# Three equal pairs of PSUM banks for both kinds of attention scores, in half steps, with a new order of the work

## The chip, the cores and the metric

One core of a Trainium2 chip runs the whole program. The metric is the device time of one execution in microseconds (us), from the median of several runs. Five engines work side by side, each through an instruction stream of its own, and wait for each other by semaphores: TensorE (PE; its weight loads are shown as PEld), VectorE (DVE), ScalarE (ACT), GpSimd (POOL), and the sync engine (SP), which issues the DMAs.

## The reference

A decoder of two layers works on x of 8 x 128 x 128 (8 batches, 128 tokens, 128 features) in fp32. Its six parts each end in `x = layernorm(x + part(x))`, and the kernel calls them layers 1 to 6:

```
1  self-attention, 16 heads of 8, with a position code, its own residual and layernorm
2  cross-attention to ctx (8 x 128 x 256), 8 heads of 16, key mask as floats
3  mixture of experts: 2 shared and 16 routed (32 wide), the best 2 routed per token
4  Mamba: convolution of 4 taps, gelu, a selective scan over 128 tokens with 16 states
5  cross-attention to ctx without projections, 8 heads of 16, key mask as integers
6  mixture of experts: 8 experts, 256 wide, the best 2 per token
```

An attention is, for each batch and head, `softmax(q @ k.T / sqrt(d)) @ v`, with the maximum of each row taken off before the exponential.

## The kernel before

**Groups and steps.** The 8 batches are two groups (0 and 1) of four; a group's 512 tokens are worked on as 128 x 512 tiles. One list, `PLAN`, written out by hand, holds steps (name, layer, group, number), 213 in all. Every engine goes through the same list in the same order and does its own share of each step, so the list fixes the order of each engine's instructions, and the two groups are interleaved through it. In the list's short names a digit is a batch (layer 1) or a pair of batches (layers 2 and 5), and for layers 3, 4 and 6 a bare digit is a block of experts (`block`) or a chunk of two states of the scan (`chunk`).

**The steps of attention.** The heads lie in four quarters of 32 rows (quads), and a matmul of one quad uses 32 of TensorE's 128 rows.

- `s0a`, `s0b` (`scores`): scores of quads 0 and 1 (a), or 2 and 3 (b), of one batch, tokens of the queries on the partitions. VectorE (`maxima`, line 799) takes the negated row maxima of both banks in one reduction; after b it splits them into a high and a low part (lines 807, 808; in layer 5 also line 806).
- `m0` (`maxima_t`): TensorE transposes the maxima, VectorE (`maxima_to_rows`, line 818) spreads them into `max_t`, in one of two halves of that buffer by turns.
- `e0` (`scores_t`): transposed scores, with keys on the partitions, all four quads: matmuls of ones with `max_t` (line 470, bf16) subtract the maximum, then the keys meet the queries (line 476). ScalarE (`exponentials`, lines 1109 and 1113) writes `probs[0]` and `probs[1]`.
- `w0` (`weigh`): probabilities times values; ScalarE copies the result to `weighed_t`. `t0` (`to_tok`): TensorE transposes back, VectorE divides by the sums.
- `project`, `norm`, `second_norm`: output projection, residual sum (line 860, or 869 in layer 5), statistics, a power on GpSimd (`deviations`), and the normed `x_tok`. `keys` and `prepare` make keys, values and queries.

**The banks.** PSUM has 8 banks of 2 KB; the kernel names six slots: 0 to 3 are one bank each, 4 and 5 two banks each. `claim(s, ...)` makes TensorE wait until the last user of slot s has released it (a semaphore that the reader raises) and counts the fillings in `nth`. `scores` claims slots 0 and 1, always; `scores_t` claims slots 4 and 5, both for one step. So two halves of scores follow each other through the same two banks. Slots 0 and 1 also serve projections and routing, 4 and 5 also the blocks of layers 3 and 6 and the chunks of layer 4.

**The other layers.** `route` makes the logits and the two best experts (from line 897 on VectorE), `gate_rows` splits the gates into three bf16 parts, a block is gate and up matmuls, a silu on ScalarE, products on VectorE (`hidden`, lines 945 and 965) and the down matmul (line 588). In layer 4, `mamba_in` does the convolutions (line 651), `mamba_dt` and `mamba_ln` the step sizes, and a chunk is: B and C spread over the partitions by matmuls with rows of `sel32_b` (line 672), decays on ScalarE (line 1174), and on VectorE the drive (line 999), the scan (line 1004) and the read-out (line 1012), then sums on GpSimd. Layer 6 spreads a gate the same way (line 622). `sel32_b` (shown as `sel_b`) is made by `tables` on VectorE (line 729): a 128 x 32 matrix, each column repeated 128 times. `taps` is a product on GpSimd. The sync queue loads the taps after the last `weigh` of layer 1 and the values of layer 5 after that of layer 2.

The order before, around the places that matter below:

```
PLAN += item("s0b s1a m0 s1b e0 s2a m1 s2b w0", 1, 0) + item("s0a", 1, 1)
...
PLAN += item("mamba_dt", 4, 0) + item("gate_rows 0", 3, 1) + item("mamba_ln", 4, 0) + item("1", 3, 1)
PLAN += item("0", 4, 0) + item("2", 3, 1) + item("keys", 5, 0) + item("3", 3, 1) + item("1 2", 4, 0)
PLAN += item("4", 3, 1) + item("3 4", 4, 0) + item("project", 3, 1) + item("5", 4, 0)
...
PLAN += item("norm", 4, 0) + item("0", 4, 1) + item("prepare s0a", 5, 0) + item("1 2", 4, 1)
PLAN += item("s0b", 5, 0) + item("3", 4, 1) + item("keys", 5, 1) + item("4 5", 4, 1)
PLAN += item("s1a", 5, 0) + item("6 7", 4, 1) + item("m0 s1b", 5, 0) + item("finish", 4, 1)
```

Of the kernel before, what the change touches and what calls it, by code (L numbers as in the profile page):

```python
# [26 lines left out]
STAGE = 6  # L27

B, S, D = 8, 128, 128
NG = 2  # L30
G = B // NG
T = G * S
NQ = 4
# [33 lines left out]
def decoder(nc, packed, rows, ik_row, ik_tok, taps_row, x, ctx_t, v_ctx, out):  # L67
# [6 lines left out]
    with ExitStack() as stack:  # L74
# [18 lines left out]
        sel32_b = sb("sel32_b", [128, 32, 128], bf16)  # L93
# [36 lines left out]
        probs = [sb(f"probs{i}", [128, 2, 512]) for i in range(2)]  # L130
        weighed_t = sb("weighed_t", [128, T])
# [60 lines left out]
        nth = {}  # L192
# [13 lines left out]
        exp_ready, weighed, weighed_t_ready = sem("exp_ready"), sem("weighed"), sem("weighed_t_ready")  # L206
# [73 lines left out]
        PLAN = item("prepare s0a", 1, 0) + item("prepare", 1, 1)  # L280
        PLAN += item("s0b s1a m0 s1b e0 s2a m1 s2b w0", 1, 0) + item("s0a", 1, 1)
        PLAN += item("m2 e1 s3a t0 s3b w1", 1, 0) + item("s0b", 1, 1) + item("e2 t1", 1, 0) + item("s1a", 1, 1)
        PLAN += item("w2 m3", 1, 0) + item("s1b m0", 1, 1) + item("e3", 1, 0) + item("s2a", 1, 1)
        PLAN += item("t2 w3", 1, 0) + item("m1 s2b e0", 1, 1) + item("t3", 1, 0) + item("s3a", 1, 1)
        PLAN += item("masks", 2, 0) + item("m2 w0", 1, 1) + item("project", 1, 0) + item("e1 s3b", 1, 1)
        PLAN += item("norm", 1, 0) + item("t0 w1 e2", 1, 1) + item("second_norm", 1, 0)
        PLAN += item("keys prepare", 2, 0) + item("m3 w2", 1, 1) + item("s0a", 2, 0) + item("t1 e3", 1, 1)
        PLAN += item("s0b", 2, 0) + item("t2 w3", 1, 1) + item("s1a", 2, 0) + item("t3", 1, 1)
        PLAN += item("m0", 2, 0) + item("project", 1, 1) + item("s1b", 2, 0) + item("norm", 1, 1)
        PLAN += item("taps", 4, 0) + item("e0 m1", 2, 0) + item("second_norm", 1, 1) + item("keys", 2, 1)  # L290
        PLAN += item("w0", 2, 0) + item("prepare", 2, 1) + item("e1", 2, 0) + item("s0a", 2, 1)
        PLAN += item("t0", 2, 0) + item("s0b", 2, 1) + item("w1", 2, 0) + item("s1a", 2, 1) + item("t1", 2, 0)
        PLAN += item("tables", 3, 0) + item("m0", 2, 1) + item("project", 2, 0) + item("e0 s1b", 2, 1)
        PLAN += item("norm", 2, 0) + item("w0 m1", 2, 1) + item("route", 3, 0) + item("t0 e1 w1", 2, 1)
        PLAN += item("gate_rows 0 1 2 3 4", 3, 0) + item("t1", 2, 1) + item("finish project norm", 3, 0)
        PLAN += item("project", 2, 1) + item("mamba_in", 4, 0) + item("norm", 2, 1) + item("route", 3, 1)
        PLAN += item("mamba_dt", 4, 0) + item("gate_rows 0", 3, 1) + item("mamba_ln", 4, 0) + item("1", 3, 1)
        PLAN += item("0", 4, 0) + item("2", 3, 1) + item("keys", 5, 0) + item("3", 3, 1) + item("1 2", 4, 0)
        PLAN += item("4", 3, 1) + item("3 4", 4, 0) + item("project", 3, 1) + item("5", 4, 0)
        PLAN += item("finish", 3, 1) + item("6", 4, 0) + item("norm", 3, 1) + item("7 finish", 4, 0)  # L300
# [1102 lines left out]
```

## Time and profile before

| | |
|---|---|
| median of 3 runs | 454.19 us (454.17 to 455.37) |
| the profiled execution | 453.79 us, of which 452.0 us from the first to the last instruction |
| mean granted TensorE clock | 0.815 of full speed (full is 2.4 GHz, the other level 1.2 GHz) |

The trace is of that one execution. Busy shares are of a stretch; TensorE's matmuls are pipelined with modelled ends, so its busy time is an upper bound of its work. A granted clock of 0.75 over a stretch means half of it at each level. One fp32 matmul leaves two records.

### The profile page before, as it was taken

The numbers are of one execution on the slowest core, as the hardware profiler recorded it, in microseconds if no ns is written. First come the engines' busy times: TensorE is split into PE (matmuls) and PEld (weight loads), VectorE is DVE, ScalarE is ACT, GpSimd is POOL, SyncE is SP. The second block draws the span as 40 slices with busy tenths as digits, with TensorE's granted clock in tenths as the row PEclk, the third lists the DMA queues.
The fourth block names the chain that finished last, engine by engine and source line by source line (L and its number), as shares of the span: only waits on it lengthen the run. The fifth ranks groups of instructions, "written<-read, shape, count | busy, mean of one in ns | idle before, by whom it ended". The sixth has DMA issues, their size and how long they took to land.

```text
span 452.0 us, 4855 instructions
## 1 busy us (share of the span) xinstructions
PE 338.6 (75%) x1736; PEld 168.9 (37%) x1736; DVE 295.7 (65%) x606; ACT 148.2 (33%) x215; POOL 89.0 (20%) x77
## 2 busy tenths in 40 slices
PE   4678988978678968676437846267668999999992
PEld 2333454555455343322103321015444444434440
DVE  1565688567746563988897499997666455734534
ACT  1342244422334244564411482212405323322221
POOL 5300002205000010026464005595000000000000
PEclk9686899868885999696755955555956999999998
DMA  8910000010201000000000000000000000000001
GB/s 270 433 44 1 2 0 1 13 37 0 25 1 16 7 2 0 0 0 1 0 0 1 1 1 0 0 0 1 1 1 1 0 1 0 0 1 0 1 0 46
DMA packets 12583, 10.32 MB, mean 23 GB/s; under 512 B 8848, under 2 KB 11024, under 8 KB 12432
## 3 DMA queue, kind: packets, MB, share of 16 engines
q1 hardware_dynamic: 12560, 10.01, 6.9%
q8 instruction: 14, 0.23, 0.2%
q14 instruction: 9, 0.07, 0.1%
HBM read 9.49 MB, written 0.52 MB: 22 GB/s over the span
## 4 chain that ended last, share of the span: by engine, by line
PE 50%; DVE 30%; issue 12%; ACT 5%; POOL 1%; DMA 1%; POOLq 0%; DVEq 0%; SPq 0%; ACTq 0%
DVE k_heads L1004 7%; PE psum L450 7%; DVE neg_max L799 6%; PE psum L588 5%; PE psum L634 5%; PE psum L626 5%; PE psum L602 4%; PE psum L651 4%; DVE k_heads L999 3%; PE psum L401 3%; PE psum L476 3%; PE psum L408 3%; PE psum L499 3%; DVE x_tok L846 2%; DVE stats L834 1%
## 5 line engine op out<-in xcount | busy, mean ns | idle before, releaser
L1221 POOL TENSOR_TENSOR rstd<-var_eps,half 128x4 f32<-128x4 f32 x14 | 14.2, 1012 | 269.7 <-DVE var_eps L839 269.7
L799 DVE TENSOR_REDUCE neg_max<-psum 128x8 f32<-128x1024 f32 x32 | 39.1, 1223 | 28.3 <-PE psum L450 28.3
L672 PE MATMUL psum<-bc_parts,sel_b 96*128 96x512 bf16 x64 | 28.3, 546 | 38.6 <-DVE q_heads L1012 24.7
L1132 ACT ACTIVATE silu<-psum 128x512 f32<-128x512 f32 x42 | 25.1, 598 | 87.4 <-PE psum L634 62.6
L965 DVE TENSOR_TENSOR hidden<-silu,psum 128x512 f32<-128x512 f32 x32 | 22.0, 687 | 36.9 <-ACT silu L1132 36.9
L588 PE MATMUL psum<-hidden,pack_moe 128*128 128x512 f32 x84 | 44.0, 605 | 2.6 <-DVE hidden L945 1.4
L1004 DVE TENSOR_TENSOR_SCAN k_heads<-decay,k_heads 128x1024 f32<-128x1024 f32 x16 | 37.3, 2330 | 0.7 <-ACT decay L1174 0.2
L626 PE MATMUL psum<-x_t,pack_moe 128*128 128x512 f32 x64 | 33.0, 597 | 0.8 <-ACT probs L1113 0.8
L1174 ACT ACTIVATE decay<-att_t,neg_a 128x508 f32<-128x508 f32 x32 | 21.0, 711 | 32.7 <-DVE k_heads L1004 32.4
L1232 POOL TENSOR_TENSOR x_res<-x_res,h_tok 128x512 f32<-128x512 f32 x14 | 30.8, 2200 | 1.1
L672 PEld LDWEIGHTS psum<-bc_parts,sel_b 96*128 96x128 bf16 x64 | 4.7, 108 | 60.7 <-DVE q_heads L1012 34.3
L1229 POOL TENSOR_TENSOR h_tok<-q_heads 128x512 f32<-128x512 f32 x14 | 19.6, 1401 | 33.1 <-DVE q_heads L1012 33.0
L450 PE MATMUL psum<-k_heads,q_t 32*128 32x512 f32 x64 | 20.8, 724 | 6.6 <-DVE neg_max L799 5.2
L588 PEld LDWEIGHTS psum<-hidden,pack_moe 128*128 128x128 f32 x84 | 15.6, 193 | 24.4 <-issue 16.8
L602 PE MATMUL psum<-x_t,pack_moe 128*128 128x512 f32 x40 | 23.2, 720 | 1.1 <-DVE k_heads L999 0.5
L1109 ACT ACTIVATE probs<-psum 128x1024 f32<-128x1024 f32 x16 | 15.5, 1023 | 18.7 <-PE psum L476 18.7
L846 DVE TENSOR_SCALAR x_tok<-h_tok,mean_var,rstd 128x128 f32<-128x128 f32 x48 | 17.3, 422 | 5.7 <-POOL rstd L1221 5.6
L999 DVE TENSOR_TENSOR k_heads<-psum,x_pe 128x1024 f32<-128x1024 f32 x16 | 19.4, 1215 | 1.8 <-PE psum L672 1.7
L1012 DVE TENSOR_TENSOR q_heads<-psum,k_heads 128x1024 f32<-128x1024 f32 x16 | 19.6, 1224 | 0.5
L1074 ACT COPY weighed_t<-psum 128x512 f32<-128x512 f32 x16 | 9.4, 586 | 29.1 <-PE psum L499 26.9
L401 PE MATMUL psum<-pack_first,x_tok 128*128 128x128 f32 x40 | 7.8, 327 | 14.6 <-DVE x_tok L846 12.9
L651 PE MATMUL psum<-padded,v_space 128*128 128x512 f32 x32 | 16.6, 677 | 1.4 <-issue 0.7
(188 smaller groups left out, 623.7 us busy)
## 6 DMA issues: line engine op xcount, KB each, us to landing
pack_moe<-in_pack_moe SPq DMA_DIRECT2D x1, 3076.0 KB, 17.5
ctx_sb<-in_ctx_t SPq DMA_DIRECT2D x2, 512.0 KB, 9.3
pack_moe<-in_pack_moe SPq DMA_DIRECT2D x1, 968.0 KB, 10.2
rows_sb<-in_rows SPq DMA_DIRECT2D x1, 896.0 KB, 7.3
x_tok<-in_x SPq DMA_DIRECT2D x2, 256.0 KB, 3.4
decay<-in_ik_row SPq DMA_DIRECT2D x1, 512.0 KB, 8.3
v_space<-in_taps_row SPq DMA_DIRECT2D x1, 512.0 KB, 3.6
v_heads_x<-in_v_ctx SPq DMA_DIRECT2D x8, 64.0 KB, 3.0
```

Source lines behind the costliest of these rows:

```text
L450: last = mm(dst[s][:, i * n * S:(i + 1) * n * S], queries(layer, g)[rows, at(batch)], heads[g][rows, :, at(batch)], start=layer == 1, stop ...
L588: mm(slot[3], w[:, k * 128:(k + 1) * 128], hidden[n % 3][:, :], start=k == 0, stop=k == blocks - 1).then_inc(hidden_used, 1)
L602: last = mm(dst[:, i, :], W[name][:, k * 128:(k + 1) * 128], x_t[g][:, :], start=True, stop=True)
L626: mm(dst[:, 0, :], W["w1"][:, k * 128:(k + 1) * 128], x_t[g][:, :], start=True, stop=True)
L651: last = mm(dst.rearrange("p (b l) -> p b l", b=G), w_taps[:, s, tap, :], padded[g][:, :, tap:tap + S], start=tap == 0, stop=tap == 3)
L672: last = mm(dst[:, i, :], sel32_b[0:96, kind * NSTATE + c * NS + i, :], bc_parts[g][:, :], start=True, stop=True)
L799: v.tensor_reduce(by_quad[:, 2 * half:2 * half + 2, 0:4], psum[:, 0:2, :].rearrange("p s (j k) -> p s j k", j=4), AX, ALU.max, negate=True ...
L846: last = v.tensor_scalar(dst[g][:, b, :], h_tok[g][:, b, :], mean_var[g][:, b, 0:1], rstd[g][:, b:b + 1], ALU.subtract, ALU.mult)
L999: v.tensor_tensor(drive[g], slot[4], delta_u[g].unsqueeze(1).broadcast_to([128, NS, T]), ALU.mult).then_inc(bc_used, 1)
L1004: v.tensor_tensor_scan(state[g].rearrange("p n l -> p (n l)"), decay[c % 2][:, :, :].rearrange("p n l -> p (n l)"), drive[g].rearrange("p ...
L1132: sc.activation(silu[n % 2][:, :], slot[4 + k % 2][:, 0, :], ACT.Silu).then_inc(silu_ready, 1)
L1232: last = p.tensor_tensor(y_sum[g], y_sum[g], y_pair[g], ALU.add)
```

## The change

`scores` and `scores_t` no longer have banks of their own. There are three equal pairs of banks: slots 0 and 1 together, slot 4, and slot 5. A half of scores, and now also a half of transposed scores (`e0a`: quads 0 and 1; `e0b`: quads 2 and 3), claims the pair whose last claim is the oldest, whoever made it. `scores_t` becomes two steps of the plan, each with a filling semaphore, an exponential and a release of its own. The reader waits once for the pair where it waited for two slots. `probs` and `weighed_t` become lists, of one buffer as before (`NPROBS`, `NWEIGHED`). `maxima_to_rows` waits for the transposed scores of two batches back. `sel32_b` shrinks to 128 x 32, and the matmuls read its column with a stride of 0 as their 128 columns of weights. The plan is laid out anew.

```diff
-        sel32_b = sb("sel32_b", [128, 32, 128], bf16)
+        sel32_b = sb("sel32_b", [128, 32], bf16)
...
+        PAIRS = [(0, 1), (4,), (5,)]
+
+        def pair_at(label):
+            return (psum[:, 0:2, :], slot[4], slot[5])[paired[label]]
+
+        def pair_full(label):
+            return full[PAIRS[paired[label]][0]], nth[label]
...
+        PLAN = item("prepare", 1, 0) + item("prepare", 1, 1) + item("s0a s0b s1a m0", 1, 0)
+        PLAN += item("s0a", 1, 1) + item("s1b e0a", 1, 0) + item("s0b", 1, 1) + item("e0b m1 s2a s2b w0", 1, 0)
+        PLAN += item("m0", 1, 1) + item("e1a e1b", 1, 0) + item("s1a", 1, 1) + item("t0", 1, 0)
+        PLAN += item("s1b", 1, 1) + item("s3a s3b w1 m2", 1, 0) + item("e0a e0b s2a", 1, 1) + item("t1", 1, 0)
+        PLAN += item("w0", 1, 1) + item("m3", 1, 0) + item("tables", 3, 0) + item("e2a e2b e3a", 1, 0)
+        PLAN += item("t0", 1, 1) + item("w2", 1, 0) + item("m1", 1, 1) + item("masks", 2, 0)
+        PLAN += item("e3b", 1, 0) + item("e1a s2b", 1, 1) + item("w3 t2", 1, 0) + item("s3a e1b", 1, 1)
+        PLAN += item("t3", 1, 0) + item("s3b m2", 1, 1) + item("project", 1, 0) + item("w1 m3 e2a e2b", 1, 1)
+        PLAN += item("norm", 1, 0) + item("e3a w2 t1", 1, 1) + item("second_norm", 1, 0)
+        PLAN += item("keys prepare", 2, 0) + item("t2 e3b", 1, 1) + item("s0a s0b", 2, 0) + item("w3", 1, 1)
+        PLAN += item("s1a", 2, 0) + item("t3", 1, 1) + item("s1b m0", 2, 0) + item("project", 1, 1)
+        PLAN += item("e0a m1", 2, 0) + item("norm second_norm", 1, 1) + item("keys", 2, 1)
+        PLAN += item("e0b e1a w0", 2, 0) + item("prepare", 2, 1) + item("e1b", 2, 0) + item("s0a s0b", 2, 1)
+        PLAN += item("t0 w1", 2, 0) + item("s1a", 2, 1) + item("t1", 2, 0) + item("s1b m0", 2, 1)
+        PLAN += item("project", 2, 0) + item("e0a e0b m1 w0", 2, 1) + item("norm", 2, 0) + item("route", 3, 0)
+        PLAN += item("t0", 2, 1) + item("keys", 5, 0) + item("e1a e1b", 2, 1) + item("taps", 4, 0)
+        PLAN += item("w1", 2, 1) + item("gate_rows", 3, 0) + item("t1", 2, 1) + item("0", 3, 0)
+        PLAN += item("project", 2, 1) + item("1", 3, 0) + item("norm", 2, 1) + item("2", 3, 0)
+        PLAN += item("route", 3, 1) + item("3 4", 3, 0) + item("gate_rows", 3, 1) + item("finish", 3, 0)
+        PLAN += item("0", 3, 1) + item("project", 3, 0) + item("1", 3, 1) + item("norm", 3, 0)
+        PLAN += item("2", 3, 1) + item("mamba_in mamba_dt", 4, 0) + item("keys", 5, 1) + item("mamba_ln", 4, 0)
+        PLAN += item("3 4", 3, 1) + item("0 1", 4, 0) + item("project", 3, 1) + item("2", 4, 0)
+        PLAN += item("finish", 3, 1) + item("3 4 5 6", 4, 0) + item("norm", 3, 1) + item("7 finish", 4, 0)
         PLAN += item("mamba_in", 4, 1) + item("project", 4, 0) + item("mamba_dt mamba_ln", 4, 1)
+        PLAN += item("norm", 4, 0) + item("0 1 2 3 4 5", 4, 1) + item("prepare", 5, 0) + item("6 7", 4, 1)
+        PLAN += item("s0a s0b", 5, 0) + item("finish", 4, 1) + item("s1a m0", 5, 0)
+        PLAN += item("project norm", 4, 1) + item("e0a e0b s1b", 5, 0) + item("prepare", 5, 1)
+        PLAN += item("w0 m1", 5, 0) + item("s0a s0b", 5, 1) + item("e1a t0 e1b", 5, 0)
+        PLAN += item("s1a m0 s1b", 5, 1) + item("w1 t1", 5, 0) + item("e0a", 5, 1) + item("project", 5, 0)
+        PLAN += item("m1", 5, 1) + item("norm", 5, 0) + item("e0b", 5, 1) + item("route", 6, 0)
+        PLAN += item("w0 e1a e1b t0", 5, 1) + item("gate_rows", 6, 0) + item("w1", 5, 1) + item("0", 6, 0)
...
+            def claim_pair(label, sem_, value):
+                p = min(range(3), key=lambda p: max(claimed[s] for s in PAIRS[p]))
+                for s in PAIRS[p]:
+                    claim(s, None, sem_, value)
+                filled[PAIRS[p][0]] += 1
+                nth[label], paired[label] = filled[PAIRS[p][0]], p
+                return pair_at(label)
...
-            def scores_t(layer, g, b):
+            def scores_t(layer, g, b, u):
...
-                dst = [claim(4 + u, ("scores_t", layer, g, 2 * b + u), exp_ready, exp_rank(layer, g, b, u))
-                       for u in range(2)]
-                for r in range(NQ):
-                    mm(dst[r // 2][:, r % 2, :], ones_b[rows_of_quad(r), 0:128],
...
+                label = "scores_t", layer, g, b, u
+                dst = claim_pair(label, exp_ready[u], exp_rank(layer, g, b, u))
+                for i in range(2):
+                    rows = rows_of_quad(2 * u + i)
+                    mm(dst[:, i, :], ones_b[rows, 0:128], max_t[g][rows, b % 2, :, :].rearrange("p a b -> p (a b)"),
+                       start=True, stop=False)
...
-                        last = mm(dst[:, i, :], sel32_b[0:96, kind * NSTATE + c * NS + i, :], bc_parts[g][:, :],
+                        row = kind * NSTATE + c * NS + i
+                        last = mm(dst[:, i, :], sel32_b[0:96, row:row + 1].broadcast_to([96, 128]), bc_parts[g][:, :],
                                   start=True, stop=True)
...
-                v.tensor_copy(sel32_b[:, :, :], W["sel32"].unsqueeze(2).broadcast_to([128, 32, 128])
-                              ).then_inc(tables_ready, 1)
+                v.tensor_copy(sel32_b[:, :], W["sel32"]).then_inc(tables_ready, 1)
...
-                    u = 2 * (b - 1) - 1
-                    dve.wait_ge(full[4 + u % 2], nth["scores_t", layer, g, u])
+                    for u in range(2):
+                        dve.wait_ge(*pair_full(("scores_t", layer, g, b - 2, u)))
```

## Rows read from the trace of the kernel before

**Rows 1.** The page's head and engine totals: busy us, share of span, instructions.

```profile
span 452.0 us, 4855 instructions
...
PE 338.6 (75%) x1736; PEld 168.9 (37%) x1736; DVE 295.7 (65%) x606; ACT 148.2 (33%) x215; POOL 89.0 (20%) x77
```

**Rows 2.** Busy us by stretch: stretch, length, engines (instructions), granted clock, DMA share, GB/s.

```profile
23.30:67.90 44.60, 38.04 (x317) 18.35 (x319) 28.53 (x51) 15.80 (x20) 0.00 (x0) 0.85 0.01 4
67.90:84.50 16.60, 14.36 (x135) 7.92 (x132) 12.37 (x39) 6.39 (x8) 5.10 (x5) 0.90 0.01 2
84.50:95.20 10.70, 8.56 (x89) 5.77 (x88) 6.17 (x12) 3.70 (x5) 0.00 (x0) 0.94 0.15 50
95.20:113.70 18.50, 15.54 (x123) 10.31 (x123) 13.92 (x37) 5.53 (x10) 7.54 (x7) 0.76 0.00 1
113.70:127.10 13.40, 9.38 (x83) 7.46 (x85) 8.33 (x12) 2.90 (x5) 0.00 (x0) 0.78 0.22 21
127.10:136.70 9.60, 6.77 (x76) 5.08 (x73) 5.42 (x19) 3.60 (x6) 1.02 (x1) 0.86 0.01 2
136.70:193.40 56.70, 44.98 (x177) 21.97 (x176) 36.15 (x120) 24.11 (x34) 2.01 (x2) 0.87 0.05 5
193.40:265.60 72.20, 41.87 (x103) 15.15 (x103) 57.92 (x71) 28.86 (x38) 27.98 (x19) 0.73 0.00 1
265.60:309.00 43.40, 24.47 (x73) 8.30 (x73) 42.72 (x32) 11.03 (x17) 27.20 (x15) 0.50 0.00 0
309.00:339.80 30.80, 21.68 (x190) 15.73 (x194) 18.77 (x52) 8.42 (x14) 4.55 (x4) 0.72 0.01 1
339.80:353.00 13.20, 10.80 (x115) 5.79 (x115) 8.76 (x36) 7.56 (x12) 0.00 (x0) 0.75 0.01 1
353.00:442.00 89.00, 86.98 (x236) 38.77 (x228) 42.81 (x102) 23.10 (x37) 2.01 (x2) 1.00 0.00 0
```

**Rows 3.** Timeline, 53.9 to 57.9 us: start, us, engine, line, operation, idle before.

```profile
54.02 1.13 PE L450 MATMUL psum<-k_heads,q_t 32*128 32x512 f32 x4 [0.26 <-DVE neg_max L799]
...
55.26 1.22 DVE L799 TENSOR_REDUCE neg_max<-psum 128x8 f32<-128x1024 f32 x1 [0.77 <-PE psum L450]
...
55.34 0.40 PE L470 MATMUL psum<-max_t,ones_b 32*128 32x512 bf16 x4
...
55.57 1.03 PE L476 MATMUL psum<-q_heads,k_t 32*128 32x512 f32 x8
...
56.63 1.13 PE L450 MATMUL psum<-k_heads,q_t 32*128 32x512 f32 x4
...
57.87 1.23 DVE L799 TENSOR_REDUCE neg_max<-psum 128x8 f32<-128x1024 f32 x1 [0.24 <-PE psum L450]
```

**Rows 4.** Timeline of TensorE alone, 28.5 to 30.6 us.

```profile
28.63 1.64 PE L450 MATMUL psum<-k_heads,q_t 32*128 32x512 f32 x3 [1.25 <-DVE neg_max L799]
29.23 0.61 PE L470 MATMUL psum<-max_t,ones_b 32*128 32x512 bf16 x2
29.29 1.06 PE L450 MATMUL psum<-k_heads,q_t 32*128 32x512 f32 x1
```

**Rows 5.** Timeline of VectorE alone, from a stretch of blocks and one of chunks.

```profile
152.53 0.69 DVE L945 TENSOR_TENSOR hidden<-x_res,psum 128x512 f32<-128x512 f32 x1
...
155.33 0.69 DVE L945 TENSOR_TENSOR hidden<-x_res,psum 128x512 f32<-128x512 f32 x1
...
299.34 1.21 DVE L999 TENSOR_TENSOR k_heads<-psum,x_pe 128x1024 f32<-128x1024 f32 x1
...
304.10 1.22 DVE L999 TENSOR_TENSOR k_heads<-psum,x_pe 128x1024 f32<-128x1024 f32 x1
```

**Rows 6.** Groups by line and shape: busy us, mean ns of one, idle before, releasers.

```profile
L588 PEld LDWEIGHTS psum<-hidden,pack_moe 128*128 128x128 f32 x84 | 15.6, 193 | 24.4 <-issue 16.8 <-DVE hidden L965 3.8 <-DVE hidden L945 3.5
...
L672 PEld LDWEIGHTS psum<-bc_parts,sel_b 96*128 96x128 bf16 x64 | 4.7, 108 | 60.7 <-DVE q_heads L1012 34.3 <-DVE k_heads L999 16.2 <-issue 3.7
...
L729 DVE CAST sel_b<-pack_first 128x4096 bf16<-128x4096 f32 x1 | 2.3, 2283 | 0.0
```

More of the change, by code:

```diff
@@ L285, in decoder @@
[L285 to L295, printed above, removed]
@@ L323, in decoder @@
         NTH = {name: ranked(*only(name)) for name in
-               ("scores", "maxima_t", "scores_t", "weigh", "to_tok", "route", "gate_rows", "block")}
+               ("scores", "maxima_t", "weigh", "to_tok", "route", "gate_rows", "block")}
         NTH["lows"] = ranked(*((l, g, n // 2) for _, l, g, n in only("scores") if n % 2))
+        for u in range(2):
+            NTH["scores_t", u] = ranked(*(step for step in only("scores_t") if step[3] % 2 == u))
         NTH["project"] = ranked(*only("project", (1, 2)))
@@ L364, in block_nth, with earlier_weigh, earlier_exp, probs_of @@
             return NTH["block"]["block", layer, g, k]
[L366 to L369 removed]
+        def earlier_weigh(layer, g, b, by):
+            i = NTH["weigh"]["weigh", layer, g, b] - by
+            return only("weigh")[i][1:] if i >= 0 else None
+        def earlier_exp(layer, g, b, u, by):
+            i = NTH["scores_t", u]["scores_t", layer, g, 2 * b + u] - by
+            return [(l, g_, n // 2) for _, l, g_, n in only("scores_t") if n % 2 == u][i] if i >= 0 else None
+        def probs_of(layer, g, b, u):
+            return probs[u][NTH["scores_t", u]["scores_t", layer, g, 2 * b + u] % NPROBS]
+        def weighed_t_of(layer, g, b):
+            return weighed_t[NTH["weigh"]["weigh", layer, g, b] % NWEIGHED]
         SUMMING = set()
@@ L436, in scores @@
                 many, n = batches(layer, b), heads_in(layer, b)
-                dst = [claim(s, ("scores", layer, g, b, half, s), max_ready, max_rank(layer, g, b, half))
-                       for s in range(2)]
+                label = "scores", layer, g, b, half
+                dst = claim_pair(label, max_ready, max_rank(layer, g, b, half))
                 if layer > 1:
@@ L796, in maxima @@
                 by_quad = neg_max[g][:, b, :].rearrange("p (q r) -> p q r", q=NQ)
-                for s in range(2):
-                    dve.wait_ge(full[s], nth["scores", layer, g, b, half, s])
+                label = "scores", layer, g, b, half
+                dve.wait_ge(*pair_full(label))
                 v.tensor_reduce(by_quad[:, 2 * half:2 * half + 2, 0:4],
-                                psum[:, 0:2, :].rearrange("p s (j k) -> p s j k", j=4), AX,
+                                pair_at(label).rearrange("p s (j k) -> p s j k", j=4), AX,
                                 ALU.max, negate=True).then_inc(max_ready, 1)
```

111 lines of the change are left out of this document (47 added, 64 removed).

## The prediction

> **What bounds the kernel now.** I read the page's engine totals first [rows 1], then the busy time of every engine stretch by stretch [rows 2], then the timeline at three places [rows 3 to 5], and last two groups by shape [rows 6]. The totals name no bound: TensorE is busy for 338.6 of 452.0 us and VectorE for less. The stretches do; I cut them at steps that both orders have: the first projection's sum (67.9), group 0's first scores in layer 2 (84.5), its routing in layer 3 (136.7), the first chunk (193.4), the last chunk's end (309.0), group 0's routing in layer 6 (339.8).
>
> From 353.0 to 442.0 (layer 6) TensorE is busy for 86.98 of 89.0 us at the full granted clock: that stretch is fixed work. From 193.4 to 309.0 (the chunks of layer 4) VectorE is the bound: 57.92 of 72.2 us and then 42.72 of 43.4, with TensorE at a granted clock of 0.73 and 0.50. From 23.3 to 136.7 (attention of layers 1 and 2) and from 309.0 to 339.8 (layer 5) neither engine is full: in 23.3 to 67.9 TensorE shows 38.04 of 44.6, VectorE 28.53, at a clock of 0.85. There the two wait for each other. [rows 3] show the cycle: a half of scores takes TensorE 1.13 us, its maximum takes VectorE 1.22, and the next half starts only when that has released banks 0 and 1. Start to start that is 57.87 - 55.26 = 2.61 us, of which 2.35 is work in series and 0.26 is handing over.
>
> **The change part by part.** The sum is made on the profiled execution (453.79 us, span 452.0); the median of the runs is 0.4 us above it.
>
> *Three pairs.* A half can now be computed while the previous one is reduced, so the cycle falls from 2.61 us towards what VectorE needs. And halves on different quarters of TensorE's rows can run side by side: in [rows 3] all four quarters of a transposed-score step (eight records) take 1.03 us, about as long as the two quarters of a scores half (1.13; each fp32 matmul leaves two records). That they do so across two steps is seen in [rows 4]: the last record of a scores half starts at 29.29, after the ones matmuls of the step behind it have started at 29.23. I count about 20 such neighbours in the new order (s0a s0b; e0a of one group with s0b of the other; e1a e1b and so on), so 64 halves (32 of each kind) make some 44 pieces of TensorE work where 32 halves and 16 whole steps made 48.
>
> The price of the split stands against it: a half of transposed scores with no partner costs TensorE about as much as a whole step, so a step in two lone halves costs about 2 x 1.13 where it cost 0.40 + 1.03 = 1.43, that is 0.83 more.
>
> In 23.3 to 67.9 VectorE makes 14 maxima by the plan. By the same point the new order has made one half more, one normalization more and the tables: 28.53 + 2.5 = 31 us on VectorE (an estimate: one maximum of 1.22 and small operations). On TensorE it is 38.04 x 0.85 = 32.3 at full clock, less a unit for the pairs, plus what the other group is ahead: 32 again. So the floor is 32 against 44.6. Two engines that feed each other don't reach it: half the distance is 6 us, which is also what I get when I lay the new order out by hand with these durations (the first projection at about 61.5).
>
> From 67.9 to 136.7, two stretches (16.6 and 18.5 us) are chains of norms and projections through four engines, and the pairs don't shorten them; they lose a little filler, 1 us each. The other three (10.7, 13.4 and 9.6 us, with VectorE at 6.17, 8.33 and 5.42) hold the eight halves of layer 2: a half that no longer waits saves at most 1.13 + 0.26 = 1.4, in four places, of which I take 4 us. Together 6 + 2 + 4 = 12 us. A third of it I give back to TensorE's clock, by choice and not by a row: it is granted 0.76 to 0.94 in these stretches now, and steps side by side leave it less to do between two waits. I take a gain of 8 us, with bounds of 0 and 13.
>
> The Trainium skill, "TensorE: Matmul & The Clock Gate", section "What overlaps and what doesn't", has matmuls start and end strictly in program order. [rows 4] disagree: the record at 29.23 belongs to a later step than the one at 29.29. By that rule a partner would start only after both passes of its forerunner, and the sum would be that of the in-order rival below.
>
> *The order in layers 3 and 4.* Now the last three of group 1's five layer-3 blocks lie between the chunks of group 0. The new order puts blocks 0 to 2 ahead of `mamba_in`, 3 and 4 ahead of the first chunk. A block goes by every 155.33 - 152.53 = 2.80 us [rows 5]. So the first chunk comes up to 3 x 2.8 = 8.4 us later; blocks 3 and 4 partly hide behind `mamba_dt`'s chain on ScalarE. VectorE has 56.7 - 36.15 = 20.5 us of idle time there, but its work is in order and gains a second routing and two norms between blocks. Bounds 0 and 11; I take 7 later.
>
> In the chunk stage the same three blocks are gone: 8 us of the 72.2. In 265.6 to 309.0, eight chunks at 304.10 - 299.34 = 4.76 us [rows 5] need 38.1 of the 43.4 us; the other 5.3 are layer 5's first three maxima and their small followers, which the new order has VectorE do after the last chunk. Together 13 us off, the surest term of the sum: VectorE is full there.
>
> *Layer 5.* What left the chunk stage is paid after it: 309.0 to 339.8 has VectorE at 18.77 of 30.8, so part hides, but these maxima head the chain to group 0's routing in layer 6, and the projection of layer 4 now stands ahead of s1b on VectorE. With the transposed scores of group 1 that also come earlier I take 6 us longer (bounds 2 and 14). Behind that, 339.8 to 353.0 holds e0 and m1 of group 1 at a clock of 0.75; they are done by then: 2.5 us shorter. Layer 6 keeps its 89.0.
>
> *The small table.* `sel32_b` is no longer spread out by a copy of 2.28 us [rows 6]; it goes early, where VectorE is not full, and the projection it precedes waits for TensorE, so I count nothing (bound: 2.3 gained). In its place 80 weight loads read one column 128 times over. No row shows such a load. The nearest are the same loads as they are, 108 ns, and the fp32 ones, 193 ns [rows 6]: 0 to 85 ns each. 64 of them lie in the chunk stage, where TensorE has 24.47 of 43.4 us to do; if that cover went they would cost 64 x 0.085 = 5.4. The 16 in layer 6 could cost 1.4. I take 0, since 128 columns of the same type still go in.
>
> *What else moves.* `taps` and `keys` of layer 5 are GpSimd's, and behind them on its queue wait the norms' powers; GpSimd is busy for 2.01 of 56.7 us there. The sync queue's loads of taps and values wait for the same weighings as before. Waits of `maxima_to_rows` look two batches back instead of one. Nothing for all of these.
>
> Sum: -8 + 7 - 13 + 6 - 2.5 = -10.5 us, 453.8 - 10.5 = 443.3, and 0.4 for the median: 443.7.
>
> **The rivals.**
>
> *Slower: the halves stay alone.* A wait in TensorE's stream stands ahead of all that follows. If the oldest pair is not the one that is free when a step's turn comes, the step and all behind it stand, and its neighbour has run out. If no pair overlapped, the 8 us would go and the 16 split steps cost 0.83 more each: 443.7 + 8 + 13 = 465. It decides once half of the neighbours are lost: 454. For it: the releases by exponential and by maximum come from two engines with queues of their own, and layer 5's half-clock stretch. Against it: [rows 4].
>
> *In order.* If steps don't interleave, each of 20 partners starts half a step (0.5 us) late; some 16 of them where it matters: 443.7 + 8 = 452. This is what the Trainium skill's sentence above would make of the change; [rows 4] leave it little chance.
>
> *No change.* The later first chunk costs its full 11 and the pairs bring 3: 443.7 + 4 + 5 = 453. For it: VectorE's in-order routing between blocks.
>
> *More.* The cycle gets to its floor (13) and the blocks fill idle time (4 later): 443.7 - 5 - 3 = 436.
>
> **How the numbers follow.** Forecast case 0.50 (438 to 449), slower 0.20, no change 0.12, more 0.13, in order 0.05. A difference under 0.3% (1.4 us) is about what can't be told from none. Faster takes the forecast, "more", "in order" and half of "no change": 0.74; within 0.3% the other half and a little of the slower case: 0.08; slower 0.18. The range reaches from the "more" case to past the point where the slower case has lost three in five of its pairs: 436 to 457.
>
> **What would show it.** Right: the first projection's add near 62 instead of 67.9; maxima in layer 1 about 2.2 us apart; chunks of group 0 without a block among them, group 1's eight chunks in 38 us; the last chunk's end near 295; the routing of layer 6 some 37 us after it; layer 6 as long as now. Wrong: scores halves with waits for a pair ahead of them; a first chunk later than about 195; loads of the gate rows longer than 108 ns; a layer 5 of over 45 us.

## The result, and the profile after

The changed kernel takes 433.88 us (median of four executions, 430.65 to 435.92) against 454.18 (453.87 to 455.37): a ratio of 0.954, 95% interval 0.948 to 0.961. The profiled execution took 434.87 us. The forecast was 443.7 with a range from 436: the sign was right, and the time lies below the range. The gain is twice what was forecast. Here and below, a ratio uses only executions within 1.5% of the fastest of their kernel; of e1's four these are 440.08 and 445.41.

The page's head and engine totals of the changed kernel (columns as in [rows 1]):

```profile
span 433.1 us, 4827 instructions
...
PE 323.7 (75%) x1736; PEld 159.9 (37%) x1736; DVE 290.6 (67%) x606; ACT 146.0 (34%) x213; POOL 92.8 (21%) x77
```

As many matmuls as in [rows 1] (1736) kept TensorE busy for 14.9 us less. Now the stretches of [rows 2], cut at the same steps. One cut differs: the first row starts at the second maximum of layer 1, so that the opening (all ahead of it) stands by itself. The first fence is the kernel before from that point, the second the changed kernel (busy us per engine with instructions, granted clock, DMA share, GB/s):

```profile
24.60:67.90 43.30, 36.87 (x311) 18.05 (x315) 27.68 (x49) 14.50 (x19) 0.00 (x0) 0.84 0.00 1
```

```profile
20.70:59.40 38.70, 35.45 (x331) 16.98 (x335) 29.94 (x56) 15.47 (x19) 0.00 (x0) 0.87 0.08 33
59.40:74.00 14.60, 13.07 (x143) 8.23 (x135) 11.54 (x39) 6.24 (x9) 5.11 (x5) 1.00 0.01 2
74.00:81.30 7.30, 6.32 (x75) 4.30 (x73) 6.51 (x11) 1.85 (x3) 0.00 (x0) 1.00 0.20 74
81.30:96.90 15.60, 12.64 (x117) 8.74 (x117) 10.49 (x35) 7.03 (x12) 5.08 (x5) 0.89 0.00 1
96.90:105.90 9.00, 7.97 (x89) 5.86 (x87) 7.36 (x14) 1.49 (x3) 0.00 (x0) 1.00 0.31 30
105.90:115.90 10.00, 5.87 (x66) 4.38 (x63) 5.57 (x16) 3.59 (x6) 4.97 (x5) 0.72 0.01 2
115.90:185.80 69.90, 55.87 (x201) 25.52 (x201) 40.54 (x126) 30.60 (x42) 3.43 (x4) 0.89 0.04 4
185.80:250.60 64.80, 33.11 (x80) 10.57 (x78) 54.01 (x64) 20.44 (x28) 28.49 (x17) 0.60 0.00 1
250.60:289.10 38.50, 17.75 (x52) 4.59 (x52) 37.95 (x26) 10.49 (x17) 27.68 (x13) 0.52 0.00 0
289.10:323.00 33.90, 25.53 (x232) 18.87 (x236) 22.84 (x58) 11.09 (x18) 4.55 (x4) 0.78 0.00 0
323.00:335.20 12.20, 10.67 (x103) 6.40 (x104) 8.10 (x34) 5.71 (x9) 0.00 (x0) 0.76 0.01 2
335.20:423.30 88.10, 85.83 (x220) 38.05 (x218) 43.96 (x106) 22.37 (x36) 2.02 (x2) 1.00 0.01 3
```

Read the lengths first, each against its row of [rows 2] (us; the differences add up to the 18.9 between the spans, 0.1 of rounding aside):

| part | before | after | difference | forecast |
|---|---|---|---|---|
| opening, to the second maximum | 24.6 | 20.7 | -3.9 | 0 |
| attention of layers 1 and 2, from there to group 0's routing in layer 3 | 112.1 | 95.2 | -16.9 | -8 |
| from there to the first chunk | 56.7 | 69.9 | +13.2 | +7 |
| group 0's chunks and the way to group 1's first | 72.2 | 64.8 | -7.4 | -8 |
| group 1's chunks | 43.4 | 38.5 | -4.9 | -5.3 |
| layer 5, to the routing of layer 6 | 30.8 | 33.9 | +3.1 | +6 |
| to the first block of layer 6 | 13.2 | 12.2 | -1.0 | -2.5 |
| layer 6, to its last product | 89.3 | 88.1 | -1.2 | 0 |

Then read the clock column. Between 59.4 and 81.3, and again from 96.9 to 105.9, it is 1.00; the same stretches had 0.90, 0.94 and 0.78 [rows 2].

VectorE's waits, before and after (line waited for, us in total, times, longest):

```profile
DVE neg_max L799 <- PE psum L450: 28.3, 26, 2.5
```

```profile
DVE bc_parts L921 <- PE psum L696: 12.2, 1, 12.2
...
DVE neg_max L836 <- PE psum L487: 7.8, 8, 2.4
```

The maxima's waits for scores are nearly gone: 28.3 us in 26 waits have become 7.8 in 8. And there is a new wait, one of 12.2 us, to which the experiments come.

### The profile page after: what moved, and what is told of

It reads as the page before. It is cut to its first block, busy times and chain, and to the rows that moved or that the text cites. A ratio compares the mean times of both kernels' runs of the same rounds, so it can differ in the third digit from the quotient of the medians.

```text
span 433.1 us, 4827 instructions
## 1 busy us (share of the span) xinstructions
PE 323.7 (75%) x1736; PEld 159.9 (37%) x1736; DVE 290.6 (67%) x606; ACT 146.0 (34%) x213; POOL 92.8 (21%) x77
## 4 chain that ended last, share of the span: by engine, by line
PE 43%; DVE 32%; issue 16%; ACT 6%; POOL 1%; DMA 1%; POOLq 0%; DVEq 0%; SPq 0%; ACTq 0%
DVE k_heads L1041 8%; PE psum L625 4%; PE psum L688 4%; DVE k_heads L1036 4%; PE psum L513 4%; PE psum L671 4%; PE psum L663 4%; DVE neg_max L836 4%; PE psum L445 3%; PE psum L438 3%; PE psum L487 3%; PE psum L535 3%; DVE x_tok L883 2%; DVE stats L871 2%; PE psum L546 2%
## 5 line engine op out<-in xcount | busy, mean ns | idle before, releaser
L710 PE MATMUL psum<-bc_parts,sel_b 96*128 96x512 bf16 x64 | 31.7, 603 | 48.6 <-DVE q_heads L1049 36.0
L1269 POOL TENSOR_TENSOR x_res<-x_res,h_tok 128x512 f32<-128x512 f32 x14 | 36.4, 2598 | 1.1
L663 PE MATMUL psum<-x_t,pack_moe 128*128 128x512 f32 x64 | 32.9, 595 | 0.0
L1266 POOL TENSOR_TENSOR h_tok<-q_heads 128x512 f32<-128x512 f32 x14 | 17.7, 1268 | 19.3 <-DVE q_heads L1049 19.3
L688 PE MATMUL psum<-padded,v_space 128*128 128x512 f32 x32 | 19.0, 758 | 1.4 <-issue 0.7
L639 PE MATMUL psum<-x_t,pack_moe 128*128 128x512 f32 x40 | 19.0, 597 | 0.0
L1150 ACT ACTIVATE probs<-psum,ik_keys 128x512 f32<-128x512 f32 x16 | 9.9, 686 | 24.0 <-PE psum L513 24.0
L671 PE MATMUL psum<-att,pack_moe 128*128 128x512 f32 x32 | 16.6, 598 | 1.1 <-DVE att L991 1.1
## 6 DMA issues: line engine op xcount, KB each, us to landing
pack_moe<-in_pack_moe SPq DMA_DIRECT2D x1, 3076.0 KB, 17.2
```

Source lines behind the costliest of these rows:

```text
L663: mm(dst[:, 0, :], W["w1"][:, k * 128:(k + 1) * 128], x_t[g][:, :], start=True, stop=True)
L671: mm(dst[:, 1, :], W["w3"][:, k * 128:(k + 1) * 128], x_gated[g][e % 2], start=True, stop=True).then_inc(full[s], 1)
L688: last = mm(dst.rearrange("p (b l) -> p b l", b=G), w_taps[:, s, tap, :], padded[g][:, :, tap:tap + S], start=tap == 0, stop=tap == 3)
L710: last = mm(dst[:, i, :], sel32_b[0:96, row:row + 1].broadcast_to([96, 128]), bc_parts[g][:, :], start=True, stop=True)
L1269: last = p.tensor_tensor(y_sum[g], y_sum[g], y_pair[g], ALU.add)
```

## The experiments

Each was compared with the kernel before, run on the same chip (its medians there: 455 to 457 us). Ratios are to that; the changed kernel has 0.954.

| run | median us | ratio, 95% interval |
|---|---|---|
| e1 old order, new banks | 446.94 | 0.968 (0.958 to 0.979) |
| e2 new order, fixed banks | 484.29 | 1.057 (1.048 to 1.065) |
| e3 halves never side by side | 471.22 to 501.0 | none |
| e4 first half early | 439.80 | 0.961 (0.955 to 0.967) |
| e5 old order in layers 3 and 4 | 429.44 | 0.941 (0.933 to 0.949) |
| e6 spread table | 435.98 | 0.958 (0.950 to 0.966) |
| e7 halves of a transposed step together | 438.68 | 0.964 (0.956 to 0.972) |
| e8 e5 with a second buffer | 431.47 | 0.946 (0.939 to 0.954) |
| e9 group 1's entry early | 440.06 | 0.965 (0.959 to 0.971) |
| e10 e5 with that | 433.11 | 0.952 (0.947 to 0.957) |
| e11 rotation | 445.57 | 0.978 (0.971 to 0.984) |
| e12 a step's two halves apart | 457.70 | 1.005 (0.997 to 1.013) |

**e1: the pairs without the order.** The order of before, with each `e0` written as `e0a e0b`; pairs, claims and half steps are the new ones.

```
-  PLAN += item("s0b s1a m0 s1b e0 s2a m1 s2b w0", 1, 0) + ...     (and all behind it)
+  PLAN += item("s0b s1a m0 s1b e0a e0b s2a m1 s2b w0", 1, 0) + ...
```

> The three pairs and the half steps with the order of the kernel before (each e0 of the old list is e0a e0b, one behind the other). If the pairs themselves give the gain of attention (20.8 us up to group 0's routing in layer 3), most of it stays: 437 to 444 us. If it is the new order that gives it, and the pairs only allow it, this stays within 450 to 456 us. It also brings the claims by age into the chunk stage of layer 4, where scores can take banks 4 to 7: if that hurts, the chunk stage (115.6 us from the first drive to the last read before) is longer.

Measured: 446.94 (440.08 to 448.6), between the two expectations. Its attention takes 104.1 us from the second maximum (25.1) to layer 3 (129.2), 8.0 less than before, and nothing else moves: 56.7, 72.3 and 43.4 us for the three stretches behind. 4.8 of the 8.0 lie in layer 1:

```profile
25.10:63.60 38.50, 35.34 (x307) 16.50 (x311) 27.64 (x48) 13.40 (x17) 0.00 (x0) 0.82 0.01 1
```

38.5 for 43.3 us at about the same clock (0.82 and 0.84), and TensorE is idle for 3.2 us of it instead of 6.4. So the pairs alone are worth some 8 us of attention, and the order another 9.

**e2: the order without the pairs.** Scores go to banks 0 and 1 alone, and each half of the transposed scores to a slot of its own.

```
-  p = min(range(3), key=lambda p: max(claimed[s] for s in PAIRS[p]))
+  p = 0 if label[0] == "scores" else 1 + label[4]
```

> The new order and the half steps, but scores always take banks 0 and 1, and the halves of transposed scores banks 4 and 5, or 6 and 7. If the order gives the gain: 434 to 438 us. If the free pair gives it (a second half of scores started while the first is reduced), the maxima of layer 1 stand 2.6 us apart again and the time is 443 us or more.

Measured: 484.29, 28 us slower than before on the same chip. The first row below is its layer 1, the second layer 5; then VectorE's waits for scores:

```profile
24.30:85.30 61.00, 47.14 (x331) 20.80 (x335) 30.38 (x55) 15.32 (x18) 0.00 (x0) 0.71 0.00 1
...
331.10:372.20 41.10, 28.33 (x242) 20.41 (x246) 23.06 (x59) 11.04 (x18) 4.54 (x4) 0.75 0.01 1
```

```profile
DVE neg_max L836 <- PE psum L487: 39.4, 29, 2.5
```

The new order is a bad one for the old banks: it puts two halves of scores next to each other, and the second stands in TensorE's stream until the maximum of the first is taken. So the order is worth something only with the pairs, while the pairs bring some 8 us without it (e1).

**e3 and e12: halves side by side.** In e3 every half waits on TensorE for the last one; in e12 only the second half of a step for its first.

```
 def claim_pair(label, sem_, value):
+    if last_pair and label[4] and last_pair[0][:4] == label[:4]:    (e3: if last_pair)
+        pe.wait_ge(*pair_full(last_pair[0]))
+    last_pair[:] = [label]
```

> The changed kernel, but TensorE waits before each half step until the matmuls of the half step before it are done, so that no two run side by side; banks are filled ahead of the reader as before. If running side by side is what pays, some 20 neighbours lose about 1 us each where TensorE is the one waited for: 445 us or more, with granted clocks about as they are. If only filling ahead pays: 434 to 438 us.

> The change, but the second half of a step waits on TensorE until its first half is through, where the two follow one another with no other half between. 15 of the 32 places where two halves with different row quarters stand next to each other are of this kind; the other 17, across steps, stay side by side. Two halves were read to take 1.14 us together and 1.13 alone. Theory that the neighbours carry the gain and lie mostly on the path: 15 x 1.1 = some 17 us at most, so 445 to 451 (ratio to the kernel before 0.98 to 0.99). Rival, that the pairs earn by letting a half be computed while another is reduced, and that overlap of the halves themselves is worth little: 434 to 438. Rival, that TensorE's clock falls as well once it waits between halves: over 455, with a granted clock in the stretch up to the first projection under 0.75 where the changed kernel has 0.87.

Measured: e3 took 471.2 to 501.0 us in its four executions, too far apart for a ratio, and is used for its sign alone. e12 took 457.7 with a ratio of 1.005: the whole gain is gone. That is over the first theory's 451. Its layer 1 and its scores of group 1 in layer 2, which answer to the first and fifth row of the changed kernel:

```profile
22.90:68.00 45.10, 41.21 (x333) 18.40 (x335) 30.12 (x57) 15.76 (x19) 0.00 (x0) 0.77 0.02 9
...
107.00:123.60 16.60, 15.86 (x94) 11.17 (x95) 7.56 (x13) 1.53 (x3) 0.00 (x0) 0.50 0.17 16
```

The second row is worth a long look. Much the same steps took 9.0 us with TensorE busy for 7.97 at the full clock; here they take 16.6 with 15.86, 96% of the stretch, at the lower level. The rival's clock under 0.75 in layer 1 was not met (0.77). The clock had fallen ahead of this row, and it falls in the changed kernel too: in layer 1 after a stretch of waits (TensorE busy for 1.61 of the 4 us from 20 to 24; in e12 for 2.35 from 22 to 26), in layer 2 after a wait for group 1's normed tokens. What differs is when it is back. First the changed kernel, then e12: that wait, a half of scores standing alone, and the two stretches at the lower level.

```profile
91.05 0.66 PE L438 MATMUL psum<-pack_first,x_tok 128*128 128x128 f32 x4 [1.72 <-DVE x_tok L883]
99.15 1.02 PE L487 MATMUL psum<-k_ctx_heads,q_t 32*128 32x256 f32 x8
...
25.00:35.20 10.20, 10.20 (x64) 3.96 (x64) 7.12 (x13) 2.63 (x3) 0.00 (x0) 0.50 0.01 2
93.20:96.60 3.40, 3.40 (x27) 2.73 (x28) 0.75 (x1) 1.98 (x4) 1.61 (x2) 0.50 0.02 5
```

```profile
100.40 0.66 PE L443 MATMUL psum<-pack_first,x_tok 128*128 128x128 f32 x4 [1.70 <-DVE x_tok L888]
112.60 1.91 PE L492 MATMUL psum<-k_ctx_heads,q_t 32*128 32x256 f32 x8
...
26.10:46.60 20.50, 19.75 (x87) 7.36 (x88) 10.59 (x18) 4.68 (x5) 0.00 (x0) 0.50 0.00 1
101.20:145.60 44.40, 40.89 (x243) 26.55 (x244) 20.01 (x61) 12.60 (x20) 7.83 (x8) 0.50 0.09 9
```

TensorE is busy for nearly all of these, and yet e12 stays at the lower level for 20.5 and 44.4 us where the changed kernel has 10.2 and 3.4. The edit brings that (mean granted clock 0.785 to 0.797 in e12's four executions, 0.828 to 0.838 in the changed kernel's), but not simply because a half stands alone: inside the second row s1a and s1b stand alone in both kernels (1.02 us at the one level, 1.91 at the other), and layer 5, which has 4 of the 15 places, took e12 32.8 us at a clock of 0.81, the changed kernel 33.9 at 0.78.

What two neighbours cost is seen in e4's trace, TensorE alone, where a first half stands by itself and two halves come later:

```profile
13.67 1.13 PE L487 MATMUL psum<-k_heads,q_t 32*128 32x512 f32 x4 [0.60 <-issue]
...
23.42 1.14 PE L487 MATMUL psum<-k_heads,q_t 32*128 32x512 f32 x8
```

Four records take 1.13 us, eight of two steps take 1.14: here halves on different row quarters run fully side by side.

**e4: the first half ahead of group 1's preparation, as before.**

```
-  PLAN = item("prepare", 1, 0) + item("prepare", 1, 1) + item("s0a s0b s1a m0", 1, 0)
+  PLAN = item("prepare s0a", 1, 0) + item("prepare", 1, 1) + item("s0b s1a m0", 1, 0)
```

> The changed kernel with the first half of scores ahead of group 1's preparation again, as in the kernel before. If the 3.9 us by which the second maximum came earlier are due to that place alone, the time rises by 3 to 4 us, to 437 to 438. If the later steps make up for it (VectorE full in layer 1), it stays at 434.

Measured: 439.8. From the second maximum on it runs like the changed kernel (403.4 us to the end of layer 6, and 402.6); it has that maximum at 24.6 instead of 20.7. The same preparation matmuls show why, in the changed kernel and in e5, which has the changed kernel's opening:

```profile
15.42 1.12 PE L563 MATMUL psum<-x_t,pack_first 128*128 128x512 f32 x2 [0.94 <-ACT x_t L1104]
16.38 1.02 PE L565 MATMUL psum<-x_t,pack_first 128*128 128x512 f32 x2
```

```profile
16.06 2.08 PE L563 MATMUL psum<-x_t,pack_first 128*128 128x512 f32 x2 [0.67 <-ACT x_t L1104]
17.93 1.92 PE L565 MATMUL psum<-x_t,pack_first 128*128 128x512 f32 x2
```

It is the clock: granted 1.00 over these matmuls in the changed kernel, 0.50 in e5. In the traces of e5 to e11, all with the new opening, the second maximum comes at 21.3 to 24.8. So the 3.9 us of the opening belong in part to the one execution that was profiled, and the order of the opening is worth what is left; how much was not settled.

**e5: layers 3 and 4 in the old order.** Group 1's last blocks lie between group 0's chunks again.

```
-  PLAN += ... + item("2", 3, 1) + item("mamba_in mamba_dt", 4, 0) + item("keys", 5, 1) + item("mamba_ln", 4, 0)
-  PLAN += item("3 4", 3, 1) + item("0 1", 4, 0) + ...
+  PLAN += item("project", 2, 1) + item("mamba_in", 4, 0) + item("norm", 2, 1) + item("route", 3, 1)
+  PLAN += item("mamba_dt", 4, 0) + item("gate_rows 0", 3, 1) + item("mamba_ln", 4, 0) + item("1", 3, 1) + ...
```

> The change, but with layers 3 and 4 in the old order: group 1's last three blocks of layer 3 lie between the chunks of group 0 again. From group 0's routing in layer 3 to the last chunk of layer 4 the changed kernel takes 289.1 - 115.9 = 173.2 us. Theory that the new order of layers 3 and 4 costs 13 us ahead of the first chunk and gives 7.4 back in the chunks: the first chunk some 13 us after 186 - 13 = 173, group 0's chunks 72 us instead of 64.8, so the last chunk near 283 and the time 6 us lower: 428 (ratio to the kernel before about 0.942). Rival, that the first chunk is late only because the attention ahead of it became faster and something else (a load, GpSimd, the routing chain) holds it at 186: the first chunk stays near 186, the last chunk comes 7 us later and the time is 441 (0.97).

Measured: 429.44, as the theory said (428), and the lowest median of all, though its interval touches that of the change. From routing to first chunk, and group 0's chunks:

```profile
120.00:176.80 56.80, 45.13 (x177) 22.25 (x176) 36.24 (x120) 24.34 (x35) 2.03 (x2) 0.87 0.05 5
176.80:248.80 72.00, 41.42 (x103) 15.04 (x103) 57.97 (x72) 28.98 (x38) 27.99 (x19) 0.73 0.00 1
```

56.8 and 72.0 are the lengths of before (56.7 and 72.2): the order of layers 3 and 4 costs 13.1 us here and gives back 7.2. Where the 13 go is seen in the timelines, TensorE and then VectorE, of the changed kernel (first fence) and of e5 (second):

```profile
160.66 8.80 PE L688 MATMUL psum<-padded,v_space 128*128 128x512 f32 x16 [0.72 <-issue]
169.39 1.02 PE L694 MATMUL psum<-k_t,pack_mamba 128*8 128x512 f32 x2
...
159.20 0.08 DVE L1011 MEMSET decay<- 128x8 f32 x2
171.49 0.69 DVE L921 CAST bc_parts<-psum 96x512 bf16<-96x512 f32 x1 [12.20 <-PE psum L696]
...
185.80 1.23 DVE L1036 TENSOR_TENSOR k_heads<-psum,x_pe 128x1024 f32<-128x1024 f32 x1 [2.79 <-PE psum L710]
```

```profile
150.61 7.11 PE L688 MATMUL psum<-padded,v_space 128*128 128x512 f32 x16 [0.73 <-issue]
...
160.07 0.23 DVE L934 COPY logits<-psum 128x64 f32<-128x64 f32 x1 [6.55 <-PE psum L614]
```

VectorE waits while TensorE convolves in both orders. The old one has group 1's last norm of layer 2 and its routing between `mamba_in` and `mamba_dt`: VectorE does part of the norm there, waits 6.6 us for the logits, and routes while TensorE goes on with `mamba_dt`. The new order has nothing there, and VectorE stands for 12.2 us in `mamba_dt`, with blocks 3 and 4 behind it. By these traces that is 5.6 of the 13.1 us; VectorE is busy for 4.3 us more ahead of the first chunk (40.54 for 36.24, three blocks more), and it waits 2.8 us for the first chunk's rows, which stand behind the last blocks on TensorE. e5 takes all of it back at once; the parts were not tried one by one.

**e6: the table spread over 128 columns again.**

```
-  sel32_b[0:96, row:row + 1].broadcast_to([96, 128])
+  sel32_b[0:96, row, :]                                  (and the wide copy in tables)
```

> The change, but with the small table spread out over 128 columns again, so that the 80 weight loads read dense columns. Theory that loads of one column read 128 times over cost nothing on the path and that the copy of 2.28 us is hidden: 434 within 2 us, and the loads of the table 108 ns instead of 115. Rival, that those loads cost up to 85 ns each and are not covered: 5 us faster (429). Rival, that the copy at its new early place in layer 1 is on the path there: 436, with the first projection's add 2 us later than 59.4.

Measured: 435.98, not told apart from 433.88. The loads of the changed kernel, then those of e6 and its copy (busy us, mean ns, idle before):

```profile
L710 PEld LDWEIGHTS psum<-bc_parts,sel_b 96*128 96x128 bf16 x64 | 5.0, 115 | 74.4 <-DVE q_heads L1049 48.2 <-DVE k_heads L1036 20.8 <-DVE bc_parts L925 3.1
```

```profile
L710 PEld LDWEIGHTS psum<-bc_parts,sel_b 96*128 96x128 bf16 x64 | 4.9, 115 | 74.3 <-DVE q_heads L1050 48.2 <-DVE k_heads L1037 20.8 <-DVE bc_parts L926 3.1
...
L767 DVE CAST sel_b<-pack_first 128x4096 bf16<-128x4096 f32 x1 | 2.3, 2283 | 0.0
```

115 ns either way: one column read 128 times costs nothing, and the 108 ns of [rows 6] against 115 is not its doing. The copy is hidden: from the second maximum to the first projection e6 takes 38.3 us, the changed kernel 38.7.

**e7: both halves of a transposed step at the place of the first.**

```
+  moved = []                       (behind the PLAN; moved then becomes the PLAN)
+  for step in PLAN:
+      if step[0] != "scores_t": moved.append(step)
+      elif step[3] % 2 == 0: moved += [step, (step[0], step[1], step[2], step[3] + 1)]
```

> The change, but with both halves of every transposed-score step at the place of the first, so that only the scores keep steps of their own. Theory that laying the halves apart matters little, since the gain comes from the pairs: 434 to 437 (ratio to the kernel before 0.955 to 0.962). Rival, that the places of the single halves carry the gain of the order over that of the banks alone (447 with the old order, 0.968): 441 to 447.

Measured: 438.68, between the two expectations and nearer to the first. Its attention takes 98.5 us instead of 95.2. So most halves could stand together; some 3 to 4 us come from the places of single ones.

**e8: e5 with `NPROBS = 2`,** a second buffer for each half's exponentials.

> As the run with the old order in layers 3 and 4, with a second buffer for each half's exponentials. In the changed kernel the exponentials waited 1.3 us in all for weighings that still read their buffer, so the theory says no difference from that run within 1.5 us. Rival, that this wait is what sets the pace of layer 1 behind the pairs: the first projection's add 2 us or more earlier than 59.4.

Measured: 431.47, not told apart from 429.44. Behind the opening its stretches are those of e5 to 0.2 us each (39.3 for 39.5 to the first projection): a second buffer shortens none of them.

**e9 and e10: group 1's entry into layer 4 among group 0's last chunks,** in the changed kernel and in e5.

```
-  ... item("3 4 5 6", 4, 0) + item("norm", 3, 1) + item("7 finish", 4, 0) + item("mamba_in", 4, 1) + ...
+  ... item("3", 4, 0) + item("norm", 3, 1) + item("4", 4, 0) + item("mamba_in", 4, 1) + item("5", 4, 0)
+  + item("mamba_dt", 4, 1) + item("6", 4, 0) + item("mamba_ln", 4, 1) + item("7 finish", 4, 0) + ...
```

> The change, with group 1's entry into layer 4 (mamba_in, mamba_dt, mamba_ln) among group 0's last chunks instead of behind them, which the new order makes possible because group 1 has finished layer 3 by 198. In the changed kernel 20.7 us pass between the last read of group 0 and the first drive of group 1, with VectorE busy for 10.6 of them. Theory: the 10 us of waiting go and some 4 to 6 come back, because TensorE's 9.1 us of convolution then stand ahead of a chunk's rows: 428 to 430 (ratio to the kernel before 0.942 to 0.947). Rival, that VectorE, in order, waits in mamba_dt for the chain through ScalarE as long as it waited behind the chunks: 434 or more.

> As the run with the old order in layers 3 and 4 (429.4; ratio to the kernel before 0.941), with group 1's entry into layer 4 among group 0's last chunks. Theory: a gain of 3 to 6 us on that run, 424 to 427. Rival: group 1 is through layer 3 only at about 215 there, so the chain has too few chunks to hide behind: the same time as that run or 3 us more.

Measured: 440.06 and 433.11. Both theories missed; the rivals' times (434 or more, and up to 3 us above e5) came nearer, by another way. The two chunk stretches of e9 take 65.6 + 43.5 = 109.1 us where the changed kernel takes 103.3. Its VectorE, then GpSimd:

```profile
224.05 1.23 DVE L1037 TENSOR_TENSOR k_heads<-psum,x_pe 128x1024 f32<-128x1024 f32 x1 [6.61 <-PE psum L711]
...
243.43 1.64 DVE L1030 TENSOR_TENSOR x_pe<-att_t,k_t 128x512 f32<-128x512 f32 x1
```

```profile
242.93 1.59 POOL L1270 TENSOR_TENSOR x_res<-x_res,h_tok 128x512 f32<-128x512 f32 x1
```

A chunk's rows stood behind the convolutions for 6.6 us, and VectorE's small operations got slower beside GpSimd's sums (last section): VectorE is busy for 53.57 + 42.85 = 96.4 us in the two stretches, against 92.0.

**e11: pairs in rotation instead of by age.**

```
-  p = min(range(3), key=lambda p: max(claimed[s] for s in PAIRS[p]))
+  p = len(paired) % 3
```

> The change, with the pair of a half taken in rotation instead of by age. Theory: the two choices are the same wherever only halves claim pairs and differ only where projections, weighings or transposes claimed a bank between them, so the time is the same within 2 us (434). Rival, that a pair just taken by another step is then hit by rotation: TensorE waits for it and layer 1 or 2 gets 4 us or more longer (438).

Measured: 445.57, half of the gain gone: the rival's time. Its attention takes 100.4 us. Projections and weighings claim the same banks, and the age counts them; a rotation does not. That TensorE then waits for a pair is only in part what the trace shows: of the 5.2 us, 1.2 are time in which it was not busy and 3.0 its clock (table below). In this trace another 3.2 lie in the opening, which differs from one execution to the next.

## Why the prediction was wrong

**The step that failed** is "a third of it I give back to TensorE's clock, by choice and not by a row". The clock went the other way, and it was the largest part of the error. Take TensorE's time from the second maximum to the routing of layer 3, as the six rows above and their counterparts in other traces give it: what it was not busy; busy times granted clock, added up (its work, if at full speed); and the rest, what the lower clock added. The clocks are rounded, so the last two are good to some 0.5 us, and each row is one execution.

| attention, us | all | not busy | work at full clock | added by the clock |
|---|---|---|---|---|
| before | 112.1 | 20.6 | 76.9 | 14.6 |
| e1 pairs, old order | 104.1 | 16.0 | 75.3 | 12.8 |
| e2 order, fixed banks | 132.4 | 28.5 | 78.4 | 25.5 |
| e11 rotation | 100.4 | 15.1 | 74.7 | 10.6 |
| e12 step's halves apart | 112.4 | 11.2 | 76.4 | 24.8 |
| the change | 95.2 | 13.9 | 73.7 | 7.6 |

Waiting and work gave 9.9 us (20.6 + 76.9 less 13.9 + 73.7), where I had 12 ahead of the give-back. The clock gave 7.0, where I took 4 away. (The traces of e4 to e6 and e8 to e10, with the same order of the attention behind the opening, take 94.1 to 95.9 us in all, with 5.7 to 9.3 in the last column.) Those 11 us, and the 3.9 of the opening, less the 2.1, make the 12.8 by which the attention was off. e12 shows that the table is more than bookkeeping: its TensorE waits less than the changed kernel's and has only 2.7 us more to do, but the clock adds 17.2. I had argued that less work between two waits lowers the clock. What the rows show is the opposite sign: with the halves side by side the clock is sooner back at its full level (10.2 and 3.4 us, against 20.5 and 44.4 in e12). Why the chip grants it so was not tried.

**The rest of the attention**: layer 1 gave 4.6, not 6 (in bursts: two maxima 1.13 us apart, then a gap, not one each 2.2); the two chains 4.9, not 2; the other three stretches 7.4, not 4. I had counted about 20 neighbours; the plan has 32.

**The first chunk later, +7 with bounds 0 and 11**: +13.2, out of bounds. I priced three blocks by VectorE's cadence and took its idle time as cover. The blocks themselves cost about what I priced (4.3 + 2.8 = 7.1). I did not look at what stands between `mamba_in` and `mamba_dt` in each order: there VectorE waits 12.2 us for 6.6. This error of 6.2 us hid half of the first, by luck.

**The chunk stage, -13**: right, -12.3, with 64.8 and 38.5 us (64.2 and 38.1 by the forecast). **Layer 5, +6**: +3.1, within its bounds; why only half was not tried. **-2.5 behind it**: -1.0. **The table at nothing**: right (e6).

**The rivals.** "In order" is out: 1.14 us for eight records. The Trainium skill says two things here. "TensorEngine Tiling (Array Packing)", section "Key Properties", lets tiles of different rows execute their matmuls in parallel: the rows agree, across steps too. "TensorE: Matmul & The Clock Gate", section "The mechanism", under "What overlaps and what doesn't", has matmuls start and end in program order: [rows 4] do not bear that out, with a later step's record at 29.23 ahead of an earlier one's at 29.29. "The halves stay alone" did not come, but its price was right: lost with half of the neighbours at 454, I wrote; e12 takes 15 of 32 away and is at the time of before. That it fits is luck: it priced them by TensorE's time, of which e12 has 2.7 us more in its attention, and most of the loss is the clock's. "No change" had the first chunk (11 us later) nearly right and the pairs wrong. "More" at 436 was the nearest, by another way.

## What to carry to other kernels

Where TensorE's granted clock can fall, don't book its change by a guess of sign: split each stretch into waiting, work at full clock and what the clock adds, and ask of an edit what it does to each. A new buffer scheme can be worth half alone and a new order worse than nothing (e1's span is 8.4 us shorter than that of before, of the change's 18.9; e2 loses 28 us), so judge and test them as a pair, and let the choice of buffer count every user. When steps move, look for what the old order kept between a long TensorE step and the step that waits for it; taking the old order of layers 3 and 4 back made the fastest version here (e5, 429.4).

## What the runs showed of the hardware

**The clock under a busy TensorE.** In e12 the granted clock stayed at the lower level from 101.2 to 145.6, with TensorE busy for 40.89 of 44.4 us. In the changed kernel it was back 3.4 us after it had fallen behind the same wait, and s1a and s1b ran at the full level. The kernels differ in that the second half of a step waits for the first.

**VectorE beside GpSimd.** A product of two 128x512 operands in SBUF (line 1030 in e9) took 691 ns alone and 1641 ns beside GpSimd's sums; the products that read PSUM kept their 1.22 us. The group's line in e9 (min, median, max of the two):

```profile
L1030 DVE TENSOR_TENSOR x_pe<-att_t,k_t x2: 691/1166/1641, 181.2 to 243.4; 128x512 f32<-128x512 f32 x2
```

The Trainium skill, "SBUF — State Buffer", section "SBUF: two separate sides", has the two engines share a pair of ports that one instruction holds to its end, also where VectorE reads two operands of SBUF; the row agrees: GpSimd's sum started at 242.93 and took 1.59, VectorE's product took from 243.43 to 245.07.
